# Four layers of linear attention: GpSimd sums the two turned parts of the first tile's q, so that its output is one product, and one turned q of the second tile moves ahead of kv's mask

## The chip, the cores and the metric

The kernel runs on one Trainium2 chip, on all 8 of its cores. Each core takes one of the 8 sequences of the input (256 tokens by 128 features, float32) and computes its whole output; the cores exchange nothing. The metric is device time in microseconds (us) of the slowest core.

The engines are named as in the profile: PE is TensorE's matmul, PEld its load of the stationary operand, DVE is VectorE, ACT is ScalarE, POOL is GpSimd. Each has its own queue, worked off in order, and waits on semaphores for the others.

## The reference, cut to what matters

The program is a chain of four blocks, each followed by a residual sum and a layer norm: a gated mix, a mixture of experts, a block of two convolutions with **four layers of linear attention** and a feed-forward part, and a feed-forward part with ternary weights. The change lies in the attention layers:

```python
def linear_attention(x, Wq, bq, Wk, bk, Wv, bv, g, bb):
    q = gelu(x @ Wq + bq) + 0.21
    k = gelu(x @ Wk + bk) + 0.21
    v = x @ Wv + bv
    q_r = rope(q)                    # x * cos + swapped(x) * sin
    k_r = rope(k)
    # 16 heads of 8 features
    kmean = mean(k over tokens)
    z = 1.0 / (q . kmean + 1e-06)    # one number for each token and head
    kv = (k_r^T v) / n               # within each head
    out = (q_r kv) * z
    return layernorm(out + x, g, bb)
```

## The kernel before, in words

The 256 tokens are two tiles, t = 0 and 1, of 128 tokens. The four layers (i = 0 to 3) are unrolled; the text counts them as the first to the fourth. k and v are held with tokens on the partitions. q is made turned, features on the partitions and tokens along the free axis, so that a tile of q can be PE's stationary operand as it stands. The second term of rope needs q with neighbouring features swapped; since those lie on partitions, a second product with swapped weights makes it (`qsg`).

Each engine's order is written out by hand. One layer, from the normed input of the layer before:

- PE: for each tile the mean of k (line 651) and the two q products (line 656, `bank` 2 and 7); then k_r by v in three products into one bank: the first tile as one product of `kr0` (line 661), the second as two, of its cos part `kc` (line 664) and its sin part `ks` (line 666); then the denominators: a constant part (line 670) and `qg` by `kmh` for each tile (line 674). Then, for each tile, the output: `qc` by `kvm` (line 680) and `qs` by `kvm` (line 681) into one bank, and a transpose of the layer's input `hF` (line 684) into another. Then work for the next layer: weights with the norm's gain folded in (lines 576 and 581), the transposed sums (line 587), k and v of the next layer (line 593), and after the norm the transposes of `xhat` (line 368).
- ACT: `qg` and `qsg` (gelu) of the first tile, then of the second (all line 939), then `hF` (line 943), then in each layer one cast of 1024 columns of the last block's weights (line 830), then copies of PE's transposes (line 884).
- DVE: `kc` and `ks` of the first tile (lines 1234 and 1236), v of both tiles (line 1202), `kc` and `ks` of the second tile, `kmh` twice (line 1253), `qc` and `qs` of the first tile (`turned_q`, line 1243), then `kvm`, which is the bank of k_r by v times the head mask (line 1259), `qc` and `qs` of the second tile (line 1243), z (line 1263), then output times z (`divided`, line 1269), plus the input (`with_h`, line 1276), and the norm (lines 332, 338, 345) of both tiles, staggered.
- POOL: `kr0` = `kc` + `ks` of the first tile (line 1430), then the power -1/2 of the variance of each tile (line 362).

`turned_q(t, part)` waits for ACT's tile and multiplies (q + 0.21) by cos (part 0, into `qc`) or by sin (part 1, into `qs`), both inputs from SBUF. `Steps` turns names into semaphore counts: each engine has one semaphore for each layer, and `after("q0", 1)` is the count once the second of the two steps named `q0` is done.

PE works a float32 product off in two passes, so the profile shows each product as two weight loads and two matmuls: the 16 of line 680 are 2 tiles x 2 passes x 4 layers. In the profile `qc`, `qs`, `kc`, `ks` and `kvm` carry those names, `kr0` is kr, and `kv_p` and the other weights that share its storage are named expert.

Of the kernel before, what the change touches and what calls it, by code (L numbers as in the profile page):

```python
# [15 lines left out]
ALU = mybir.AluOpType  # L16
# [3 lines left out]
P = 128  # L20
CORES, N, D = 8, 256, 128
T = N // P
# [3 lines left out]
L = 4  # L26
# [84 lines left out]
def norm_steps(before=(), ends=("apply",), order=abreast):  # L111

    return [(f"{n}{t}", 1) for n, t in order((*before, "stats", "aggr"))] + [(f"{n}{t}", 1) for t in range(T) for n in ends]
# [12 lines left out]
def build(nc, a, out):  # L126
    ctx = ExitStack()
    with ctx:
        def sb(name, shape, dt=F32):
            return ctx.enter_context(nc.sbuf_tensor(name, shape, dt))  # L130

        def sem(name):
            return ctx.enter_context(nc.semaphore(name))
# [24 lines left out]
        def tile(t):  # L158
            return slice(t * P, (t + 1) * P)
# [63 lines left out]
        def in_slots(slot, *shape):  # L223
# [18 lines left out]
        qc = sb("qc", [P, N])  # L242
        qs = sb("qs", [P, N])
        kmh = sb("kmh", [P, HEADS])
        kr0 = sb("kr0", [P, D])
        kvm = sb("kvm", [P, D])
        z = sb("z", [P, T * HEADS])

# [53 lines left out]
        att_act = [Steps(sem(f"att_act{i}"), ("q0", 1), ("qsw0", 1), ("q1", 1), ("qsw1", 1), ("hF", 1),  # L302
                         *handed_act(i + 1)) for i in range(L)]
        att_vec = [Steps(sem(f"att_vec{i}"), ("turned0", 2), ("v0", 1), ("v1", 1), ("turned1", 2), ("kmh", 1), ("kmh_eps", 1),
                         ("q0", 2), ("kvm", 1), ("q1", 2), ("z", 1), *norm_steps(before=("oz", "sum"), order=staggered,
                                                           ends=("apply", "k") if i + 1 < L else ("apply",))) for i in range(L)]
        att_pool = [Steps(sem(f"att_pool{i}"), ("kr0", 1), ("rstd", T)) for i in range(L)]
        ffn_pe = Steps(sem("ffn_pe"), ("up", T * FC), ("down", T), ("T", T))
        ffn_act = Steps(sem("ffn_act"), ("gelu", T * FC))

# [46 lines left out]
        def norm_power(pool, steps, vec, tag=""):  # L357

            n = T // steps.count[tag + "rstd"]
            for t in range(0, T, n):  # L360
                pool.wait_ge(vec.sem, vec.after(f"{tag}aggr{t + n - 1}"))
                nc.gpsimd.tensor_tensor(rs[:, t:t + n], mv[:, 1, t:t + n], minus_half[:, 0:n], ALU.pow).then_inc(steps.sem, 1)  # L362
# [37 lines left out]
        o_bank, h_bank = q_bank, turn_bank  # L400
# [44 lines left out]
        def _(pe):  # L445
# [19 lines left out]
            for t in range(T):  # L465
# [3 lines left out]
                                      start=(t == 0), stop=(t == T - 1))  # L469
# [101 lines left out]
            def kv_weights(i):  # L571

                pe.wait_ge(set_pool.sem, set_pool.after("centred"))
                pe.wait_ge(kv_scaled, 2 * i + 1)
                nc.tensor.matmul(kv_w_bank[i][:, 0:2 * D], centred[:], gain_w[:, i, :], start=True, stop=True)

            def kv_biases(i):

                pe.wait_ge(kv_biased, i + 1)  # L580
                nc.tensor.matmul(kv_w_bank[i][:, 2 * D:4 * D], ones[:], shift_w[:, i, :], start=True, stop=True).then_inc(kv_made, 1)  # L581
# [37 lines left out]
            for n in range(len(C1_PE)):  # L619
                for k in range(TAPS):  # L620
                    mm = nc.tensor.matmul(conv_bank[n][:, 0:N], diag1[:, n * TAPS + k, :], x2F[:, k:k + N],  # L621
                                          start=(k == 0), stop=(k == TAPS - 1))
# [3 lines left out]
            for n, (j, k) in enumerate(PE2):  # L626
                pe.wait_ge(conv_act.sem, conv_act.after(f"gelu{j}"))
                for t in range(T):
                    nc.tensor.matmul(c2_bank[t][:, 0:D], c1F[:, j, t * P + k:t * P + k + P], diag2[:, n, :],  # L629
                                     start=(n == 0), stop=False)  # L630
# [14 lines left out]
            for i in range(L):  # L645
                m, act, vec, pool = att_pe[i], att_act[i], att_vec[i], att_pool[i]
                was_act = att_act[i - 1] if i else conv_act
                pe.wait_ge(q_scaled, i + 1)
                for t in range(T):
                    pe.wait_ge(was_act.sem, was_act.after(f"k{t}"))  # L650
                    mm = nc.tensor.matmul(kmean, kg[:, t, :], mean_of[:, 0:1], start=(t == 0), stop=(t == T - 1))
                    if t == T - 1:
                        mm.then_inc(m.sem, 1)
                    pe.wait_ge(was_act.sem, was_act.after(f"nF{t}"))
                    for n in range(2):
                        mm = nc.tensor.matmul(q_bank[t][:, tile(n)], q_w[:, i, tile(n)], nF[:, tile(t)], start=True, stop=True)  # L656
                    mm.then_inc(m.sem, 1)

                pe.wait_ge(pool.sem, pool.after("kr0"))
                pe.wait_ge(vec.sem, vec.after("v0"))  # L660
                nc.tensor.matmul(kvm_bank[:, 0:D], kr0[:], kv_p[:, 0, D:2 * D], start=True, stop=False)
                pe.wait_ge(vec.sem, vec.after("v1"))
                pe.wait_ge(vec.sem, vec.after("turned1", 0))
                nc.tensor.matmul(kvm_bank[:, 0:D], kc[:, 1, :], kv_p[:, 1, D:2 * D], start=False, stop=False)
                pe.wait_ge(vec.sem, vec.after("turned1", 1))
                nc.tensor.matmul(kvm_bank[:, 0:D], ks[:, 1, :], kv_p[:, 1, D:2 * D], start=False, stop=True).then_inc(m.sem, 1)

                pe.wait_ge(set_pool.sem, set_pool.after("c21"))
                pe.wait_ge(vec.sem, vec.after("kmh_eps"))
                nc.tensor.matmul(den.rearrange("p (t h) -> p t h", t=T), c21[:], kmh_eps[:].unsqueeze(1).to_broadcast([P, T, HEADS]),  # L670
                                 start=True, stop=False)
                for t in range(T):
                    pe.wait_ge(act.sem, act.after(f"q{t}"))
                    mm = nc.tensor.matmul(den[:, t * HEADS:(t + 1) * HEADS], qg[:, tile(t)], kmh[:], start=False, stop=(t == T - 1))
                mm.then_inc(m.sem, 1)

                pe.wait_ge(vec.sem, vec.after("kvm"))
                for t in range(T):
                    pe.wait_ge(vec.sem, vec.after(f"q{t}", 1))
                    nc.tensor.matmul(o_bank[t][:, 0:D], qc[:, tile(t)], kvm[:], start=True, stop=False)  # L680
                    nc.tensor.matmul(o_bank[t][:, 0:D], qs[:, tile(t)], kvm[:], start=False, stop=True).then_inc(m.sem, 1)  # L681

                    pe.wait_ge(act.sem, act.after("hF"))
                    nc.tensor.transpose(h_bank[t][:, tile(t)], hF[:, tile(t)], ident).then_inc(m.sem, 1)

                if i + 2 < L:
                    kv_weights(i + 2)
                    early_kv(i + 1, m, act, vec, lambda: kv_biases(i + 2))
                elif i + 1 < L:
                    stay_warm(kvm_bank, 2)  # L690
                    early_kv(i + 1, m, act, vec, lambda: stay_warm(kvm_bank, 2))
                else:
                    stay_warm(kvm_bank, 6)

                    pe.wait_ge(vec.sem, vec.after("z"))
                    pe.wait_ge(tern_hi, 1)
                    for t in range(T):
                        mm = nc.tensor.matmul(down_bank[t][:, 0:D], blank[:, 0:P], blank[:, 0:D], start=True, stop=True)
                    mm.then_inc(down_blank, 1)
                turn(pe, m, xhat, turn_bank, vec, warm=q_bank[0])  # L700
# [3 lines left out]
            for t in range(T):  # L704
                pe.wait_ge(was_act.sem, was_act.after("lastF", t))
                for c in range(FC):
                    n = t * FC + c
                    if n >= len(up1_bank):
                        pe.wait_ge(ffn_act.sem, ffn_act.after("gelu", n - len(up1_bank)))
                    nc.tensor.matmul(up1_bank[n % len(up1_bank)][:, 0:P], fw1[:, c * P:(c + 1) * P], hF[:, tile(t)],  # L710
                                     start=True, stop=True).then_inc(ffn_pe.sem, 1)
# [266 lines left out]
        def _(dve):  # L978
# [3 lines left out]
            m = mix_vec  # L982
# [182 lines left out]
            m = conv_vec  # L1165
# [50 lines left out]
            def conv_summed(t):  # L1216
# [3 lines left out]
                      order=staggered)  # L1220
# [3 lines left out]
            for i in range(L):  # L1224
                m, pe, act = att_vec[i], att_pe[i], att_act[i]
# [13 lines left out]
                def turned_q(t, part):  # L1239

                    dst, src, at, by = ((qc, qg, "q", "cosF"), (qs, qsg, "qsw", "sinF"))[part]
                    dve.wait_ge(act.sem, act.after(f"{at}{t}"))
                    nc.vector.scalar_tensor_tensor(out=dst[:, tile(t)], in0=src[:, tile(t)], scalar=0.21, in1=late[:, LATE[by]][:, tile(t)],
                                                   op0=ALU.add, op1=ALU.mult).then_inc(m.sem, 1)
# [10 lines left out]
                turned_q(0, 0)  # L1255
                turned_q(0, 1)

                dve.wait_ge(pe.sem, pe.after("kvm"))
                nc.vector.tensor_tensor(kvm[:], kvm_bank[:, 0:D], late[:, LATE["headmask"]], ALU.mult).then_inc(m.sem, 1)
                turned_q(1, 0)  # L1260
                turned_q(1, 1)
                dve.wait_ge(pe.sem, pe.after("den"))
                nc.vector.reciprocal(z[:], den).then_inc(m.sem, 1)
# [9 lines left out]
                def with_h(t):  # L1273
# [5 lines left out]
                          order=staggered)  # L1279
# [18 lines left out]
            m = ffn_vec  # L1298
# [30 lines left out]
            m = ter_vec  # L1329
# [33 lines left out]
        def _(pool):  # L1363
# [63 lines left out]
            for i in range(L):  # L1427
                m = att_pool[i]
                pool.wait_ge(att_vec[i].sem, att_vec[i].after("turned0", 1))
                nc.gpsimd.tensor_tensor(kr0[:], kc[:, 0, :], ks[:, 0, :], ALU.add).then_inc(m.sem, 1)  # L1430
                norm_power(pool, m, att_vec[i])

            norm_power(pool, ffn_pool, ffn_vec, "i")
# [90 lines left out]
```

## Time and profile before

| | us |
|---|---|
| median of 3 runs (lowest, highest) | 122.39 (122.33, 122.45) |
| the profiled execution, its own time | 122.31 |
| its span on the slowest core (core 1) | 120.4 |
| spans of the eight cores | 119.2 to 120.4 |
| one attention layer, from one `kvm` to the next | 6.57 |

| engine | busy us | share of the span |
|---|---|---|
| PE | 112.8 | 94% |
| PEld | 106.9 | 89% |
| DVE | 87.7 | 73% |
| ACT | 75.1 | 62% |
| POOL | 40.9 | 34% |

The span runs from the first to the last instruction; the time of a run has some 1.9 us around it. Mean granted clock of TensorE was 0.994 to 1.000 of full speed on the eight cores. A busy PE is not PE at its peak, since matmuls are pipelined and their ends are modelled; the spans on POOL are rough. In a timeline a row gives start, length, engine, line, operation, written tile<-read tiles, shapes, count, and in brackets the idle time of the engine before it and what ended that. Matmuls overlap: two passes that start 0.11 us apart, each 0.275 us long, show as one row of 0.39 us.

### The profile page before, as it was taken

The numbers are of one execution on the slowest core, as the hardware profiler recorded it, in microseconds if no ns is written. First come the engines' busy times: TensorE is split into PE (matmuls) and PEld (weight loads), VectorE is DVE, ScalarE is ACT, GpSimd is POOL, SyncE is SP. The second block draws the span as 40 slices with busy tenths as digits, with TensorE's granted clock in tenths as the row PEclk, the third lists the DMA queues.
The fourth block names the chain that finished last, engine by engine and source line by source line (L and its number), as shares of the span: only waits on it lengthen the run. The fifth ranks groups of instructions, "written<-read, shape, count | busy, mean of one in ns | idle before, by whom it ended". The sixth has DMA issues, their size and how long they took to land.

```text
span 120.4 us, 2595 instructions; the slowest of 8 cores (119.2 to 120.4 us)
## 1 busy us (share of the span) xinstructions
PE 112.8 (94%) x874; PEld 106.9 (89%) x874; DVE 87.7 (73%) x299; ACT 75.1 (62%) x190; POOL 40.9 (34%) x67
## 2 busy tenths in 40 slices
PE   6997899999999999989998999999998997999970
PEld 6996899999999999979995979899897996999970
DVE  2047577444899799968858989898988896999132
ACT  4234884967757699758983857576573913873320
POOL 7052468727459360024745131130503060000011
PEclk9999999999999999999999999999999999999998
DMA  3899999984799994000000000000000000000001
GB/s 108 167 304 301 312 336 343 293 255 177 220 378 356 314 329 155 0 0 3 0 8 0 3 0 0 0 5 0 3 0 0 5 0 0 0 0 5 0 0 44
DMA packets 2895, 13.32 MB, mean 111 GB/s; under 512 B 321, under 2 KB 1089, under 8 KB 2498
## 3 DMA queue, kind: packets, MB, share of 16 engines
q1 hardware_dynamic: 2882, 13.15, 34.6%
q8 instruction: 7, 0.11, 0.4%
q14 instruction: 6, 0.05, 0.2%
HBM read 13.02 MB, written 0.13 MB: 109 GB/s over the span
## 4 chain that ended last, share of the span: by engine, by line
PE 83%; DVE 7%; POOL 3%; issue 2%; ACT 1%; POOLq 1%
PE bank L485 12%; PE bank L374 10%; PE bank L379 10%; PE bank L375 10%; PE bank L384 4%; PE bank L621 4%; PE bank L656 4%; PE bank L368 3%; PE bank L593 3%; PE bank L629 3%; POOL rs L362 2%; PE bank L680 2%; PE bank L710 2%; PE bank L681 1%; PE bank L581 1%
## 5 line engine op out<-in xcount | busy, mean ns | idle before, releaser
L362 POOL TENSOR_TENSOR rs<-mv,minus_half 128x1 f32<-128x1 f32 (+1 forms) x18 | 10.2, 577 | 51.2 <-DVE mv L338 51.2
L1388 POOL TENSOR_TENSOR w1lo<-expert,w1hi 128x512 fp32r<-128x512 f32 x14 | 17.9, 1294 | 12.7 <-ACT w1hi L785 12.7
L1142 DVE SCALAR_TENSOR_TENSOR p<-bank,router,g 128x256 f32<-128x256 f32 x32 | 15.3, 477 | 8.7 <-ACT g L855 6.5
L855 ACT ACTIVATE g<-bank,router 128x256 f32<-128x256 f32 x32 | 15.1, 473 | 8.5 <-PE bank L379 7.7
L374 PE MATMUL bank<-x1hi,w1hi 128*128 128x256 f32 x60 | 19.5, 325 | 0.0
L485 PE MATMUL bank<-expert,p 128*128 128x128 f32 x128 | 19.4, 275 | 0.0
L379 PE MATMUL bank<-x1lo,w1hi 128*128 128x256 f32 x64 | 17.5, 281 | 0.0
L485 PEld LDWEIGHTS bank<-expert,p 128*128 128x128 f32 x128 | 16.9, 190 | 0.4 <-ACT bank L822 0.2
L375 PE MATMUL bank<-x1hi,w1lo 128*128 128x256 f32 x60 | 16.7, 279 | 0.0
L384 PE MATMUL bank<-mean_of 128*128 128x128 f32 (+1 forms) x94 | 13.9, 291 | 1.0 <-POOL st L1368 1.0
L384 PEld LDWEIGHTS bank<-mean_of 128*128 128x128 f32 x94 | 12.9, 208 | 1.2 <-POOL st L1368 1.0
L379 PEld LDWEIGHTS bank<-x1lo,w1hi 128*128 128x128 f32 x64 | 11.8, 188 | 0.0
L374 PEld LDWEIGHTS bank<-x1hi,w1hi 128*128 128x128 f32 x60 | 11.4, 190 | 0.1
L375 PEld LDWEIGHTS bank<-x1hi,w1lo 128*128 128x128 f32 x60 | 11.4, 190 | 0.0
L785 ACT CAST w1hi<-expert 128x512 fp32r<-128x512 f32 x16 | 9.7, 611 | 2.1 <-DMA expert<-in_expert 2.1
L374 PE MATMUL bank<-w1hi,thi 128*128 128x256 f32 x32 | 8.3, 276 | 0.0
L375 PE MATMUL bank<-w1hi,tlo 128*128 128x256 f32 x32 | 8.2, 276 | 0.0
L379 PE MATMUL bank<-w1lo,thi 128*128 128x256 f32 x32 | 6.9, 276 | 0.0
L975 ACT ACTIVATE p<-bank,late 128x256 f32<-128x256 f32 x8 | 3.8, 476 | 4.6 <-PE bank L379 4.6
L374 PEld LDWEIGHTS bank<-w1hi,thi 128*128 128x128 f32 x32 | 6.0, 188 | 0.0
L375 PEld LDWEIGHTS bank<-w1hi,tlo 128*128 128x128 f32 x32 | 6.0, 188 | 0.0
L1285 DVE TENSOR_TENSOR tlo<-tern,thi 128x1024 fp32r<-128x1024 f32 x5 | 5.9, 1217 | 0.0
(219 smaller groups left out, 281.7 us busy)
## 6 DMA issues: line engine op xcount, KB each, us to landing
expert<-in_expert SPq DMA_DIRECT2D x6, 768.0 KB, 9.2
tern<-in_tern SPq DMA_DIRECT2D x1, 2816.0 KB, 19.3
att_w<-in_att_w SPq DMA_DIRECT2D x1, 1536.0 KB, 9.5
late<-in_late SPq DMA_DIRECT2D x1, 1087.5 KB, 16.4
expert<-in_expert SPq DMA_DIRECT2D x2, 512.0 KB, 7.8
expert<-in_expert SPq DMA_DIRECT2D x2, 256.0 KB, 9.3
e_b<-in_e_b SPq DMA_DIRECT2D x1, 384.0 KB, 10.8
router<-in_router SPq DMA_DIRECT2D x1, 233.0 KB, 7.0
```

What stands on the lines that cost most here:

```text
L362: nc.gpsimd.tensor_tensor(rs[:, t:t + n], mv[:, 1, t:t + n], minus_half[:, 0:n], ALU.pow).then_inc(steps.sem, 1)
L374: nc.tensor.matmul(dst, whi, xhi, start=start, stop=False)
L375: nc.tensor.matmul(dst, wlo, xhi, start=False, stop=False)
L379: return nc.tensor.matmul(dst, whi, xlo, start=False, stop=stop)
L384: nc.tensor.matmul(dst[:, 0:width], mean_of[:], mean_of[:, 0:width], start=True, stop=True)
L485: mm = nc.tensor.matmul(y_bank[e][t], p[:, e % 2, j, tile(t)], expert[:, e % SLOTS, at:at + D], start=False, stop=(j == FC - 1 and (t == T ...
L621: mm = nc.tensor.matmul(conv_bank[n][:, 0:N], diag1[:, n * TAPS + k, :], x2F[:, k:k + N], start=(k == 0), stop=(k == TAPS - 1))
L785: nc.scalar.copy(w1hi[:, e % W1SETS, half], expert[:, e % SLOTS, EXPERT["w1"]][:, half]).then_inc(w1_hi, 1)
L855: nc.scalar.activation(g[:, s % 2, :], gate_bank[s % 2][:, 0:N], ACT.Gelu_apprx_tanh, bias=router[:, at:at + 1]).then_inc(moe_gelu, 1)
L1142: nc.vector.scalar_tensor_tensor(out=p[:, e % 2, j, :], in0=up_bank[s % 2][:, 0:N], scalar=router[:, at:at + 1], in1=g[:, s % 2, :], op0=A ...
L1285: nc.vector.tensor_tensor(tlo[:, tern_cut(n)], tern[:, tern_cut(n)], thi[:, tern_cut(n)].bitcast(F32), ALU.subtract).then_inc(tern_lo, 1)
L1388: nc.gpsimd.tensor_tensor(w1lo[:, e % W1SETS, half], expert[:, e % SLOTS, EXPERT["w1"]][:, half], w1hi[:, e % W1SETS, half].bitcast(F32), ...
```

## The change

GpSimd gets one more sum in each layer, `qr0` = `qc` + `qs` of the first tile, behind `kr0`. PE's output of the first tile becomes one product, of `qr0` by `kvm`, where it was two; it waits for `qr0` in place of DVE's second turned q. The second tile keeps its two products. On DVE the cos part of the second tile's q comes ahead of `kvm`; the sin part stays behind it.

```diff
+        qr0 = sb("qr0", [P, P])
...
-                         ("q0", 2), ("kvm", 1), ("q1", 2), ("z", 1), *norm_steps(...
+                         ("q0", 2), ("q1a", 1), ("kvm", 1), ("q1b", 1), ("z", 1), *norm_steps(...
...
-        att_pool = [Steps(sem(f"att_pool{i}"), ("kr0", 1), ("rstd", T)) for i in range(L)]
+        att_pool = [Steps(sem(f"att_pool{i}"), ("kr0", 1), ("qr0", 1), ("rstd", T)) for i in range(L)]
...
                 pe.wait_ge(vec.sem, vec.after("kvm"))
                 for t in range(T):
-                    pe.wait_ge(vec.sem, vec.after(f"q{t}", 1))
-                    nc.tensor.matmul(o_bank[t][:, 0:D], qc[:, tile(t)], kvm[:], start=True, stop=False)
-                    nc.tensor.matmul(o_bank[t][:, 0:D], qs[:, tile(t)], kvm[:], start=False, stop=True).then_inc(m.sem, 1)
+                    if t == 0:
+                        pe.wait_ge(pool.sem, pool.after("qr0"))
+                        nc.tensor.matmul(o_bank[t][:, 0:D], qr0[:], kvm[:], start=True, stop=True).then_inc(m.sem, 1)
+                    else:
+                        pe.wait_ge(vec.sem, vec.after("q1b"))
+                        nc.tensor.matmul(o_bank[t][:, 0:D], qc[:, tile(t)], kvm[:], start=True, stop=False)
+                        nc.tensor.matmul(o_bank[t][:, 0:D], qs[:, tile(t)], kvm[:], start=False, stop=True).then_inc(m.sem, 1)
...
                 turned_q(0, 0)
                 turned_q(0, 1)
 
+                turned_q(1, 0)
                 dve.wait_ge(pe.sem, pe.after("kvm"))
                 nc.vector.tensor_tensor(kvm[:], kvm_bank[:, 0:D], late[:, LATE["headmask"]], ALU.mult).then_inc(m.sem, 1)
-                turned_q(1, 0)
                 turned_q(1, 1)
...
                 nc.gpsimd.tensor_tensor(kr0[:], kc[:, 0, :], ks[:, 0, :], ALU.add).then_inc(m.sem, 1)
+                pool.wait_ge(att_vec[i].sem, att_vec[i].after("q0", 1))
+                nc.gpsimd.tensor_tensor(qr0[:], qc[:, tile(0)], qs[:, tile(0)], ALU.add).then_inc(m.sem, 1)
                 norm_power(pool, m, att_vec[i])
```

## Rows read from the trace of the kernel before

**Rows 1.** The page's chain that ended last, shares by engine.

```profile
PE 83%; DVE 7%; POOL 3%; issue 2%; ACT 1%; POOLq 1%
```

**Rows 2.** The chain within the second layer: start us, us, what.

```profile
75.68 0.32 PE bank L680 x2
76.00 0.22 PE bank L681 x2
```

**Rows 3.** Timeline of the second layer, 72.5 to 79.4 us, all engines.

```profile
73.00 0.28 DVE L1236 SCALAR_TENSOR_TENSOR ks<-kg,late 128x128 f32<-128x128 f32 x1
...
73.36 0.46 POOL L1430 TENSOR_TENSOR kr<-kc,ks 128x128 f32<-128x128 f32 x1 [1.12 <-DVE ks L1236]
...
73.72 0.28 DVE L1234 SCALAR_TENSOR_TENSOR kc<-kg,late 128x128 f32<-128x128 f32 x1
...
74.47 0.37 ACT L939 ACTIVATE qg<-bank,q_bias 128x128 f32<-128x128 f32 x1
...
74.63 0.28 DVE L1243 SCALAR_TENSOR_TENSOR qs<-qsg,late 128x128 f32<-128x128 f32 x1
74.72 0.39 PE L666 MATMUL bank<-expert,ks 128*128 128x128 f32 x2
...
74.98 0.60 ACT L943 ACTIVATE hF<-nF,late 128x256 f32<-128x256 f32 x1
...
75.08 0.60 PE L674 MATMUL bank<-kmh,qg 128*128 128x16 f32 x4
75.14 0.29 DVE L1259 TENSOR_TENSOR kvm<-bank,late 128x128 f32<-128x128 f32 x1 [0.23 <-PE bank L666]
...
75.50 0.30 PEld L680 LDWEIGHTS bank<-kvm,qc 128*128 128x128 f32 x2
...
75.55 0.28 DVE L1243 SCALAR_TENSOR_TENSOR qs<-qsg,late 128x128 f32<-128x128 f32 x1
...
75.75 0.35 DVE L1263 RECIPROCAL z<-bank 128x32 f32<-128x32 f32 x1
75.83 0.39 PE L681 MATMUL bank<-kvm,qs 128*128 128x128 f32 x2
...
76.33 0.29 DVE L1269 TENSOR_TENSOR sum_t<-bank,z 128x128 f32<-128x128 f32 x1 [0.22 <-PE bank L684]
...
76.65 0.29 DVE L1276 TENSOR_TENSOR sum_t<-sum_t,bank 128x128 f32<-128x128 f32 x1
...
77.46 0.27 ACT L884 COPY expert<-bank 128x128 f32<-128x128 f32 x1 [0.95 <-PE bank L587]
...
77.74 1.06 POOL L362 TENSOR_TENSOR rs<-mv,minus_half 128x1 f32<-128x1 f32 x2 [3.92 <-DVE mv L338]
```

**Rows 4.** Timeline of the first layer, 67.7 to 70.5 us.

```profile
68.15 0.28 DVE L1243 SCALAR_TENSOR_TENSOR qs<-qsg,late 128x128 f32<-128x128 f32 x1
...
68.93 0.30 PEld L680 LDWEIGHTS bank<-kvm,qc 128*128 128x128 f32 x2
...
69.76 0.29 DVE L1269 TENSOR_TENSOR sum_t<-bank,z 128x128 f32<-128x128 f32 x1 [0.23 <-PE bank L684]
```

**Rows 5.** Line 1430 on its own: duration ns min/median/max, first and last start.

```profile
L1430 POOL TENSOR_TENSOR kr<-kc,ks x4: 456/456/458, 66.9 to 86.5; 128x128 f32<-128x128 f32 x4
```

**Rows 6.** DVE and POOL side by side at 65 and 98 us, with usual lengths.

```profile
65.32 0.73 POOL L1423 TENSOR_TENSOR x2b_t<-x_t,late 128x256 f32<-128x256 f32 x1
65.44 0.69 DVE L345 TENSOR_SCALAR xhat<-sum_t,mv,rs 128x128 f32<-128x128 f32 x1
L345 DVE TENSOR_SCALAR xhat<-sum_t,mv,rs x10: 334/347/689, 64.9 to 92.0; 128x128 f32<-128x128 f32 x10
98.11 0.35 DVE L1314 SCALAR_TENSOR_TENSOR sum_t<-xhat,rs,x2b_t 128x128 f32<-128x128 f32 x1
98.19 0.68 POOL L362 TENSOR_TENSOR rs<-mv,minus_half 128x1 f32<-128x1 f32 x1 [0.35 <-DVE mv L338]
L362 POOL TENSOR_TENSOR rs<-mv,minus_half x18: 547/548/720, 10.2 to 117.5; 128x1 f32<-128x1 f32 x16, 128x2 f32<-128x2 f32 x2
```

More of the change, by code:

```diff
@@ L304, in build @@
         att_vec = [Steps(sem(f"att_vec{i}"), ("turned0", 2), ("v0", 1), ("v1", 1), ("turned1", 2), ("kmh", 1), ("kmh_eps", 1),
-                         ("q0", 2), ("kvm", 1), ("q1", 2), ("z", 1), *norm_steps(before=("oz", "sum"), order=staggered,
+                         ("q0", 2), ("q1a", 1), ("kvm", 1), ("q1b", 1), ("z", 1), *norm_steps(before=("oz", "sum"), order=staggered,
                                                            ends=("apply", "k") if i + 1 < L else ("apply",))) for i in range(L)]
-        att_pool = [Steps(sem(f"att_pool{i}"), ("kr0", 1), ("rstd", T)) for i in range(L)]
+        att_pool = [Steps(sem(f"att_pool{i}"), ("kr0", 1), ("qr0", 1), ("rstd", T)) for i in range(L)]
         ffn_pe = Steps(sem("ffn_pe"), ("up", T * FC), ("down", T), ("T", T))
```

## The prediction

> **What bounds the kernel now.** I read the page's chain first: PE holds 83% of it [rows 1], so the question for any edit is whether it moves PE's stream or what PE waits for. Then the chain within one attention layer: there the two products of the first tile's output stand one behind the other, 0.32 and 0.22 us [rows 2], and the second tile's output comes behind them. Then the timeline of that layer [rows 3]. The reader is to see two things in it. First, PE loads weights without a gap from the denominators (line 674) into the output (line 680 at 75.50); each pass takes a slot of 0.11 us (two passes in 0.22). `kvm` ends at 75.14 + 0.29 = 75.43, 0.07 ahead of the load at 75.50, so it comes just in time. Second, DVE then idles 0.22 until 76.33, with z done since 75.75 + 0.35 = 76.10, waiting for PE's output of the first tile. From there on DVE is what leads: times z, plus input, norm, POOL's power, and the next layer's transposes. So the output of the first tile is on the path. The four layers are alike to 0.01 us in this stretch, but for the first, where the load at 68.93 comes 0.78 behind the start of the last turned q of tile 0 (68.15) [rows 4], against 0.87 in the second (74.63 to 75.50) and as much in the other two.
>
> **PE, removed.** One float32 product in each layer, two passes: 0.22 us [rows 2] of PE's stream, ahead of the release of line 1269. That is the most that the edit can give in a layer, 0.88 in all.
>
> **PE, new wait.** The load at 75.50 now needs `qr0` as well as `kvm`. Behind it in PE's queue stand the transpose of `hF`, the second tile's output and all work for the next layer, so whatever `qr0` is late delays everything. Its arrival, second layer [rows 3]: the last turned q of tile 0 ends at 74.63 + 0.28 = 74.91. POOL starts 0.08 later, as it did for `kr0` (73.28 to 73.36): 74.99. The sum is of `kr0`'s form and shape, 0.456 us in all four layers [rows 5]: 75.45. From POOL's end to PE's load no row shows a wait that counts; I take 0.06, the nearest being 0.07 from `kvm`'s end to its load, with 0.03 (PE to DVE, line 666 ending at 75.11 and `kvm` at 75.14) and 0.15 as ends. That is 75.51 undisturbed, 0.01 late.
>
> **POOL beside DVE.** The new sum runs while DVE turns the second tile's q, with two SBUF inputs, and the trace shows that such neighbours can hurt [rows 6]. A scaling on DVE that usually takes 0.347 took 0.69 when it started under a 256-wide sum on POOL: it ended at 66.13, 0.08 behind POOL's end. A power on POOL, usually 0.548, took 0.68 when it started at 98.19 under DVE's two-input line 1314, which ended at 98.46: POOL ended 0.41 behind that, so 0.548 - 0.41 = 0.14 of its start-up lay hidden under the DVE instruction. But `kc` of tile 1, two SBUF inputs, started at 73.72 under `kr0` (until 73.82) and took its usual 0.28 [rows 3]: the last 0.1 of a POOL sum blocks nothing. Applied here: the moved turned q starts when ACT's `qg` is there, 74.47 + 0.37 + 0.04 = 74.88, and ends at 75.16. POOL's sum then ends 0.456 - 0.14 = 0.32 behind that at the earliest, 75.48 in place of 75.45. With 0.06 that is a load at 75.54: a stall of 0.04 and a gain of 0.22 - 0.04 = 0.18 in the second, third and fourth layers. In the first layer [rows 4]: turned q done 68.43, POOL 68.51 to 68.97 (the moved turned q ends at 68.63, which would allow 68.95), load 69.03 for 68.93, stall 0.10, gain 0.12. The sum is 0.12 + 3 x 0.18 = 0.66 us.
>
> The Trainium skill (SBUF — State Buffer, "Who interferes with whom") puts it more strictly: the port pair that VectorE and GpSimd share is an exclusive lock, held for the whole instruction, and the loser fully blocks. It speaks against this change, and the rows on the scaling and the power agree with it in kind; read strictly, it would leave about 0.12 us of the 0.66, which is the first rival.
>
> **DVE, moved.** The turned q goes into the idle 0.23 ahead of `kvm` [rows 3]. It starts at 74.88; a turned q gives the engine free after 0.20 (75.55 to 75.75), so at 75.08, and `kvm` is released by PE at 75.14: cost nothing, with 0.06 to spare. Were that cover gone, `kvm` and with it PE's load would be late by up to 0.20 in each layer. Behind `kvm` the other turned q now starts at 75.35 for 75.55. If it is blocked by POOL's sum, it ends 0.08 behind POOL, 75.56, before the 75.63 at which it ends anyway; the second tile's output needs it near 75.87. z could go at 75.55, but waits for the denominators (75.08 + 0.60 = 75.68, plus 0.04): 75.72 for 75.75. So z ends at 76.07 and allows line 1269 from 76.10 on, 0.23 before 76.33; the new 76.15 is behind that, so z does not bind.
>
> **What is late next.** The transpose of `hF` needs ACT's line 943, done at 75.58, and comes after 75.76: covered. `with_h`, the second tile and the norm follow line 1269 at their spacing. POOL's power waits 3.92 us for DVE, ACT's copy at 77.46 waits 0.95 for PE [rows 3], so neither holds the end, and POOL's queue is empty between. Nothing there is a transfer: the change issues no DMA. All of the later blocks wait on the fourth layer's output, so the gain should reach the end.
>
> **The forecast.** 122.31 - 0.66 = 121.65 for the profiled execution; the median shown is 0.08 above that execution, so 121.73, and I say 121.7. The case's own range: at the low end the full 0.88, 121.5; at the high end 0.15 from POOL to PE in place of 0.06, which takes 0.09 x 4 = 0.36 of the 0.66, 122.1.
>
> **Rival 1, the lock held from end to end.** POOL gets nothing until the moved turned q ends, 75.16, then takes its whole 0.456: 75.62, load 75.68, stall 0.18, gain 0.04. In the first layer the moved turned q runs from 68.15 + 0.20 = 68.35 to 68.63, so 69.09 and a load at 69.15: stall 0.22, gain 0. Together 0.12, time 122.27. For it: the scaling that doubled. Against it: the hidden 0.14 of the power, and `kc` under `kr0`. Chance 0.11.
>
> **Rival 2, line 1269 is held by z.** Line 681's second pass is modelled to end at 75.83 + 0.39 = 76.22, yet line 1269 starts 0.11 later, where `kvm` followed PE by 0.03. If something in z's result holds it, only the 0.03 by which z moves is gained, 4 x 0.03 = 0.12, time 122.27. Against: DVE's own results are followed within 0.03 elsewhere (76.62 to 76.65). Chance 0.07.
>
> **Rival 3, slower: POOL loses to both turned q.** If POOL's sum has not begun to read when the second turned q starts at 75.35, that one goes first and ends at 75.63; POOL then ends at 76.09 and PE loads at 76.15, 0.65 late. Less the 0.22, that is 0.43 in each layer, 1.7 us, 124.1. It decides where POOL's start-up is 0.2 us longer than `kr0`'s, since 75.16 leaves 0.19 until 75.35. Against: 0.456 in all four instances of `kr0`, and the undisturbed kvm between the two, which reads one input from PSUM, as line 1202 does beside `kr0`. Chance 0.08.
>
> **How the numbers follow.** The forecast's case keeps 0.74. A measurement of this kernel tells about 0.2%, 0.25 us, from no change. Faster by more takes the forecast's case and a share of 0.02 of the first two rivals, where they give more than worked out: 0.76. Within it is the rest of these, 0.16. Slower is 0.08. The range goes from 121.45, the full 0.88 with 0.06 for the spread of the runs, to 122.35, which takes in the two rivals of 122.27; left out are the slower rival and the edges of the others.
>
> **What the profile would show.** Right: line 680 starts its first load 0.03 to 0.10 later against the denominators than before, once in the first tile; line 1269 starts about 0.60 behind the load; `qr0` lasts 0.46 to 0.50; the layer's period falls from 6.57 to about 6.39. The first rival shows `qr0` at 0.6 and PE idle on it for 0.18; the second PE early and line 1269 where it was; the third `qr0` at over 0.9. The forecast is wrong if `kvm` moves behind 75.14 in its layer, or if PE waits for `qr0` for over 0.2.

## The result and the profile after

The changed kernel takes 121.84 us (median of 13 runs, 121.48 to 122.05) against 122.33 for the kernel before on the same chip. The ratio is 0.9959, 95% interval 0.9949 to 0.9968, so 0.50 us less (0.39 to 0.62). The forecast was 121.7, with a sum of 0.66 us.

The page's chain of the kernel after, shares by engine, beside [rows 1]:

```profile
PE 81%; DVE 10%; POOL 3%; issue 2%; ACT 1%; POOLq 1%
```

PE gives up two hundredths of the chain and DVE takes three. The second layer in the timeline of the kernel after, the rows that answer to [rows 3]. The line numbers are a few higher (1243 is 1248, `kvm`'s 1259 is 1265, z's 1263 is 1268, 1269 is 1274, the first tile's 680 is 682), and qr is `qr0`:

```profile
74.14 0.37 ACT L944 ACTIVATE qg<-bank,q_bias 128x128 f32<-128x128 f32 x1
...
74.29 0.29 DVE L1248 SCALAR_TENSOR_TENSOR qs<-qsg,late 128x128 f32<-128x128 f32 x1
...
74.54 0.29 DVE L1248 SCALAR_TENSOR_TENSOR qc<-qg,late 128x128 f32<-128x128 f32 x1
...
74.67 0.48 POOL L1437 TENSOR_TENSOR qr<-qc,qs 128x128 f32<-128x128 f32 x1 [1.17 <-DVE qs L1248]
...
74.75 0.60 PE L675 MATMUL bank<-kmh,qg 128*128 128x16 f32 x4
74.81 0.29 DVE L1265 TENSOR_TENSOR kvm<-bank,late 128x128 f32<-128x128 f32 x1
...
75.26 0.30 PEld L682 LDWEIGHTS bank<-kvm,qr 128*128 128x128 f32 x2
...
75.39 0.36 DVE L1268 RECIPROCAL z<-bank 128x32 f32<-128x32 f32 x1
...
75.86 0.29 DVE L1274 TENSOR_TENSOR sum_t<-bank,z 128x128 f32<-128x128 f32 x1
```

Count from the start of the last turned q of tile 0 (74.63 before, 74.29 after). `kvm` starts at +0.51 before and +0.52 after: it did not move. Line 1269 starts at +1.70 before and line 1274 at +1.57 after: 0.13 gained. The load of the first tile's output comes at +0.87 before and +0.97 after: 0.10 late, of the 0.22 us that the product took. In the first layer line 1274 gained 0.08 (from +1.61 [rows 4] to +1.53). From one `kvm` to the next it now takes 6.48, 6.43 and 6.44 us, where it took 6.57; the forecast had 6.39.

One measure serves for all that follows. On each of the eight cores I took the time from the first layer's `kvm` to the fourth layer's line 1269 (the first tile's output times z), and from there to the end. It hardly depends on the core:

| kernel | `kvm` 1 to line 1269 of layer 4 (lowest, highest core) | from there to the end |
|---|---|---|
| before | 20.90 (20.89, 20.90) | 30.97 |
| after | 20.40 (20.39, 20.41) | 30.98 |

So the whole 0.50 us lies within the attention layers and none is lost behind them.

### The profile page after: what moved, and what is told of

The parts are those of the page before. It is cut to its first block, busy times and chain, and to the rows that moved or that the text cites. A ratio compares the mean times of both kernels' runs of the same rounds, so it can differ in the third digit from the quotient of the medians.

```text
span 119.8 us, 2583 instructions; the slowest of 8 cores (118.9 to 119.8 us)
## 1 busy us (share of the span) xinstructions
PE 112.1 (94%) x866; PEld 106.1 (89%) x866; DVE 88.1 (74%) x299; ACT 75.2 (63%) x190; POOL 42.8 (36%) x71
## 4 chain that ended last, share of the span: by engine, by line
PE 81%; DVE 10%; POOL 3%; issue 2%; ACT 1%; POOLq 1%
PE bank L486 12%; PE bank L375 10%; PE bank L380 10%; PE bank L376 10%; PE bank L385 4%; PE bank L622 4%; PE bank L657 3%; PE bank L594 3%; PE bank L630 3%; POOL rs L363 2%; PE bank L369 2%; PE bank L715 2%; PE bank L582 1%; PE bank L577 1%; DVE st L333 1%
```

## The experiments

In this table "attention" is the first of the two measures, a mean over the eight cores, "tail" the second. The ratios are to the kernel before, measured on the same chip.

| run | ratio (95% interval) | attention | tail |
|---|---|---|---|
| e1_move_only | 1.0004 (0.9992 to 1.0015) | 21.06 | 30.97 |
| e8_move_one_wait | 1.0002 (0.9993 to 1.0011) | 20.90 | 30.98 |
| e2_sum_only | 0.9948 (0.9931 to 0.9964) | 20.31 | 30.97 |
| e3_no_sum | 0.9906 (0.9888 to 0.9924) | 20.01 | 30.96 |
| e5_dve_sum | 0.9938 (0.9921 to 0.9956) | 20.20 | 30.99 |
| e6_swap | 0.9952 (0.9939 to 0.9965) | 20.20 | 30.98 |
| e7_swap_sum_only | 0.9928 (0.9914 to 0.9943) | 20.24 | 30.99 |
| e12_change_again | 0.9956 (0.9943 to 0.9970) | 20.40 | 30.98 |
| e13_swap_again | 0.9943 (0.9926 to 0.9960) | 20.20 | 30.96 |
| e4_late | 0.9992 (0.9981 to 1.0003) | 20.48 | 31.33 |
| e11_pad16 | 0.9984 (0.9974 to 0.9995) | 20.40 | 31.35 |
| e9_later | 1.0047 (1.0030 to 1.0063) | 21.31 | 30.97 |

### The move alone

e1_move_only, against the kernel before (the step names changed to fit):

```diff
                 for t in range(T):
-                    pe.wait_ge(vec.sem, vec.after(f"q{t}", 1))
+                    pe.wait_ge(vec.sem, vec.after("q1b" if t else "kvm"))
...
                 turned_q(0, 1)
 
+                turned_q(1, 0)
                 dve.wait_ge(pe.sem, pe.after("kvm"))
...
-                turned_q(1, 0)
                 turned_q(1, 1)
```

> The kernel before with the cos part of the second tile's q ahead of kvm, and nothing else; the first tile keeps its two products. Theory (the gain is PE's removed product less the lateness of qr0): the moved turned q fills DVE's idle 0.23 us, kvm stays, line 1269 still waits for PE; the ratio to before is 0.999 to 1.001. Rival (the move is what gives, by an earlier z or an earlier second tile): a ratio of 0.998 or less, with line 1269 starting 0.05 us or more earlier against the last turned q of tile 0.

The ratio met it, but the trace did not: its attention part is 0.16 us longer than before, 0.04 in each layer. The second layer's `kvm` and load in its timeline:

```profile
75.36 0.29 DVE L1260 TENSOR_TENSOR kvm<-bank,late 128x128 f32<-128x128 f32 x1
...
75.77 0.30 PEld L680 LDWEIGHTS bank<-kvm,qc 128*128 128x128 f32 x2
```

`kvm` ends at 75.65 and the load follows 0.12 behind, where it was 0.07 before [rows 3]. `kvm` itself still starts at +0.51, so the moved turned q had not delayed it; something between `kvm` and PE had.
```profile
L679 PEldq EVENT_SEMAPHORE  x1: 51/51/51, 75.0 to 75.0; - x1
```

```profile
L679 PEldq EVENT_SEMAPHORE  x1: 51/51/51, 75.7 to 75.7; - x1
```

It lasts 51 ns. In the kernel before it was for the turned q and was over at 75.00, half a microsecond ahead of the load; in e1 it was my second wait for `kvm`, which ends last: it ran from 75.69 to 75.74, between the end of `kvm` and the load. The Trainium skill (Perfetto Trace Analysis, "Identifying Dependency Chains") says that an instruction which waits on several engines may have such wait instructions inserted ahead of it; the trace agrees, also for two waits on one engine as here, and what one costs is measured. e8 tests it, by leaving out the doubled wait:

```diff
-                    pe.wait_ge(vec.sem, vec.after("q1b" if t else "kvm"))
+                    if t:
+                        pe.wait_ge(vec.sem, vec.after("q1b"))
```

> As e1_move_only, but with one wait for kvm ahead of the first tile's output where e1 had the same wait twice. Theory (the wait in an instruction of its own costs 0.05): from kvm's end to the load 0.07 again, as before the change, the layer lasts 6.57 and the ratio is 0.999 to 1.0. Rival (the moved turned q itself delays what PE reads): still 0.12 and 6.61.

```profile
75.24 0.29 DVE L1261 TENSOR_TENSOR kvm<-bank,late 128x128 f32<-128x128 f32 x1
...
75.60 0.30 PEld L681 LDWEIGHTS bank<-kvm,qc 128*128 128x128 f32 x2
```

`kvm` ends at 75.53 and the load follows by 0.07, the instruction of its own is gone from the trace, and the attention part is 20.90, that of the kernel before. So the move alone gives and costs nothing, and a wait in an instruction of its own costs 0.05 us where it ends last.

### The sum alone

e2_sum_only is the changed kernel with both turned q of the second tile behind `kvm`:

```diff
-                turned_q(1, 0)
                 dve.wait_ge(pe.sem, pe.after("kvm"))
                 nc.vector.tensor_tensor(kvm[:], ...
+                turned_q(1, 0)
                 turned_q(1, 1)
```

> The changed kernel with both turned q of the second tile behind kvm again. Theory (the 0.483 us of qr0 against kr0's 0.456 are the wait for the moved turned q to leave the shared inputs): qr0 is back at 0.456 in all layers, the load of the first tile's output comes 0.03 earlier in three layers, z starts 0.03 later; time between 0.1 us under and the same as the changed kernel, 121.7 to 121.85. Rival (the move is needed, since the second tile's q is late otherwise): the second tile's first load waits for the sine part, and the time is 0.2 us or more above the changed kernel.

The lengths of `qr0` in all layers (ns, min/median/max), in the kernel after and then in this one:

```profile
L1437 POOL TENSOR_TENSOR qr<-qc,qs x4: 453/483/483, 68.3 to 87.5; 128x128 f32<-128x128 f32 x4
```

```profile
L1437 POOL TENSOR_TENSOR qr<-qc,qs x4: 455/456/457, 68.6 to 87.9; 128x128 f32<-128x128 f32 x4
75.05 0.46 POOL L1437 TENSOR_TENSOR qr<-qc,qs 128x128 f32<-128x128 f32 x1 [1.17 <-DVE qs L1248]
...
75.62 0.30 PEld L682 LDWEIGHTS bank<-kvm,qr 128*128 128x128 f32 x2
```

With the moved turned q beside it the sum takes 0.483, without it 0.456. Those 0.027 us in three layers are 0.08 of the 0.09 by which the attention part is shorter (20.31 for 20.40). By the trace the sum alone does all that the change does, and the move costs it a little; the ratios, 0.9948 and 0.9959, have intervals that overlap. That the second tile needed the move is refuted. POOL ends at 75.51 and PE loads 0.11 behind.

### The ceiling

e3_no_sum:

```diff
-                        pe.wait_ge(pool.sem, pool.after("qr0"))
-                        nc.tensor.matmul(o_bank[t][:, 0:D], qr0[:], kvm[:], start=True, stop=True).then_inc(m.sem, 1)
+                        nc.tensor.matmul(o_bank[t][:, 0:D], qc[:, tile(0)], kvm[:], start=True, stop=True).then_inc(m.sem, 1)
...
-                pool.wait_ge(att_vec[i].sem, att_vec[i].after("q0", 1))
-                nc.gpsimd.tensor_tensor(qr0[:], qc[:, tile(0)], qs[:, tile(0)], ALU.add).then_inc(m.sem, 1)
```

> The changed kernel without qr0: the first tile's output is the one product of qc alone, so the sine part of rope is left out for that tile, and POOL does no second sum. It shows what one product gives with nothing to wait for. Theory (qr0 reaches PE 0.11 us late in each layer): the first load comes 0.11 earlier, then z limits line 1269 (75.75 + 0.03 in the second layer, against 75.86), so 0.08 us less in each layer: 121.84 - 0.32 = 121.5. Rival (PE would not load earlier, kvm or the denominators hold it): 121.8.

```profile
74.96 0.29 DVE L1264 TENSOR_TENSOR kvm<-bank,late 128x128 f32<-128x128 f32 x1
...
75.32 0.30 PEld L681 LDWEIGHTS bank<-kvm,qc 128*128 128x128 f32 x2
...
75.54 0.36 DVE L1267 RECIPROCAL z<-bank 128x32 f32<-128x32 f32 x1
...
75.93 0.29 DVE L1273 TENSOR_TENSOR sum_t<-bank,z 128x128 f32<-128x128 f32 x1
```

With nothing to wait for but `kvm`, the load follows it by 0.07 and the attention part is 20.01: 0.89 us under the kernel before, the full four times 0.22. So the changed kernel's 0.50 is 0.89 less 0.39 for the lateness of `qr0`. z and PE now end nearly together. z ends at 75.54 + 0.36 = 75.90, and the line that waits for it starts 0.035 behind in every layer, as in e5 below, where z is clearly last; it starts 0.61 behind the load, where the kernel after has 0.60 (75.26 to 75.86). So z holds it by 0.01. The ratio says more, 0.9906, 1.15 us (0.93 to 1.37), than the 0.89 that the attention part accounts for; the 0.04 below the interval stay open.

### What PE's wait costs

e6_swap, against the changed kernel:

```diff
-                pe.wait_ge(vec.sem, vec.after("kvm"))
                 for t in range(T):
                     if t == 0:
                         pe.wait_ge(pool.sem, pool.after("qr0"))
+                        pe.wait_ge(vec.sem, vec.after("kvm"))
```

> The changed kernel with its two waits ahead of the first tile's output exchanged: the one for qr0 is written first, the one for kvm second. In the built program one of the two stands in an instruction of its own in PE's queue and the other is carried by the product; the exchange makes the product carry the wait for qr0, which ends last. Theory (a wait in an instruction of its own costs PE 0.05 us once it ends last): from qr0's end to the load 0.06 in place of 0.11, 0.05 x 4 = 0.2 us less than the changed kernel, a ratio to before of 0.994 to 0.995. Rival (0.11 is what a signal from POOL to PE takes): still 0.11, ratio 0.996.

```profile
74.87 0.49 POOL L1437 TENSOR_TENSOR qr<-qc,qs 128x128 f32<-128x128 f32 x1 [1.18 <-DVE qs L1248]
...
75.01 0.29 DVE L1265 TENSOR_TENSOR kvm<-bank,late 128x128 f32<-128x128 f32 x1
...
75.42 0.30 PEld L682 LDWEIGHTS bank<-kvm,qr 128*128 128x128 f32 x2
```

POOL ends at 75.36 and the load follows by 0.06. The attention part is 20.20, four times 0.05 less than 20.40. The instruction of its own is now the wait for `kvm`, and in this layer it is what the load comes behind: `kvm` ends at 75.30, and the load follows it by 0.12, as in e1. Only in the first layer is `kvm` early enough (0.15 ahead of the load) to be out of the way, and there the load follows POOL by 0.05. That is the length of the signal from POOL to PE's load when the product carries the wait. The first ratio, 0.9952, could not tell that from the changed kernel, so both ran once more on one chip.

> The changed kernel once more, on the chip of the next one: the ratio to before of 0.996 again.

> e6_swap once more, beside the changed kernel on one chip: by the theory 0.2 us or 0.0016 less than it, 0.994 to 0.995; by the rival (the trace's 0.05 us in a layer is not in the time) the same as it.

The trace says the same again, 20.40 and 20.20. The ratios are 0.9956 and 0.9943: in the forecast order, 0.0013 apart, with intervals that overlap. The 0.2 us is shown by two traces each; by the times alone it is only likely.

e7_swap_sum_only has both edits, that of e6 and that of e2.

> The same exchange, and both turned q of the second tile behind kvm. Theory: qr0 lasts 0.456 and PE follows within 0.06, so its load could come 0.03 earlier than with the exchange alone, but z waits for one more turned q and then limits line 1269: within 0.1 us of the exchange alone, ratio 0.994. Rival (z does not limit): a further 0.12 us less, ratio 0.993.

```profile
74.91 0.46 POOL L1437 TENSOR_TENSOR qr<-qc,qs 128x128 f32<-128x128 f32 x1 [1.17 <-DVE qs L1248]
75.05 0.29 DVE L1264 TENSOR_TENSOR kvm<-bank,late 128x128 f32<-128x128 f32 x1 [0.22 <-PE bank L667]
...
75.46 0.30 PEld L682 LDWEIGHTS bank<-kvm,qr 128*128 128x128 f32 x2
...
75.66 0.35 DVE L1268 RECIPROCAL z<-bank 128x32 f32<-128x32 f32 x1
...
76.06 0.29 DVE L1274 TENSOR_TENSOR sum_t<-bank,z 128x128 f32<-128x128 f32 x1
```

Its attention part is 20.24, within 0.04 of the exchange alone as forecast, but for another reason than the theory's. The sum is short again and ends at 75.36, +0.82, where it was +0.86 in e6; yet the load comes at +0.92 in both. It is 0.10 behind POOL and 0.12 behind the end of `kvm` (75.35): the wait for `kvm`, in its own instruction, holds it in the second to fourth layers, and so the shorter sum gives nothing. z ends at 76.01, and line 1274 starts 0.04 behind it and 0.60 behind the load; so z comes close, but it is still PE that holds that line. Its ratio, 0.9928, is the lowest that a whole kernel reached; the trace puts it level with e6, and the intervals of the two overlap.

### The sum on DVE

e5_dve_sum, against the changed kernel: POOL's sum and PE's wait for it are taken out, both turned q stand behind `kvm`, and DVE gets:

```diff
                 turned_q(0, 1)
+                dve.wait_ge(m.sem, m.after("q0", 1))
+                nc.vector.tensor_tensor(qr0[:], qc[:, tile(0)], qs[:, tile(0)], ALU.add).then_inc(m.sem, 1)
```

> The sum on DVE in place of POOL, in DVE's idle time ahead of kvm, and both turned q of the second tile behind kvm. The sum waits for the last turned q of tile 0 (74.58 in the second layer of the changed kernel), starts at 74.61 and gives the engine free at 74.81, when kvm is due. Theory: the load comes 0.11 earlier than with POOL, z starts 0.03 later and now limits line 1269 at 75.81 in place of 75.86: 0.05 us in each layer, 121.84 - 0.2 = 121.6. Rival (kvm is pushed back, or the second tile's q is late and holds the norm): 121.9 or more.

```profile
74.62 0.28 DVE L1247 SCALAR_TENSOR_TENSOR qs<-qsg,late 128x128 f32<-128x128 f32 x1
...
74.94 0.29 DVE L1262 TENSOR_TENSOR qr<-qc,qs 128x128 f32<-128x128 f32 x1
...
75.14 0.28 DVE L1265 TENSOR_TENSOR kvm<-bank,late 128x128 f32<-128x128 f32 x1
...
75.48 0.30 PEld L681 LDWEIGHTS bank<-kvm,qr 128*128 128x128 f32 x2
...
75.75 0.35 DVE L1269 RECIPROCAL z<-bank 128x32 f32<-128x32 f32 x1
...
76.13 0.29 DVE L1275 TENSOR_TENSOR sum_t<-bank,z 128x128 f32<-128x128 f32 x1
```

It fits the gap, `kvm` stays at +0.52, the load comes right behind `kvm`, and now z is last: 75.75 + 0.35 = 76.10, and line 1275 starts 0.03 behind. The attention part is 20.20. In the first layer there was no gap of that size: its `kvm` slipped from +0.42 to +0.52 (68.15 to 68.57 before, 68.22 to 68.74 here), which lies ahead of the first measure. With it the trace has 0.70 - 0.10 = 0.60 us for this kernel. The time, 0.76 us under the kernel before (0.54 to 0.97), fits both that and the theory's 121.6, which is 0.73.

### A later sum, and a surprise on the way

e4_late, against the changed kernel:

```diff
+        pad0 = sb("pad0", [P, 4])
...
+                nc.gpsimd.memset(pad0[:], 0.0)
                 nc.gpsimd.tensor_tensor(qr0[:], qc[:, tile(0)], qs[:, tile(0)], ALU.add).then_inc(m.sem, 1)
```

> The changed kernel with a memset of 128x4 on POOL between the wait and the sum (0.10 us each on its own), which nothing else needs. Theory (qr0 is what PE waits for in each layer): load and line 1269 come 0.10 later, the time is 0.4 us above the changed kernel, ratio 0.999. Rival (z or kvm holds the end, qr0 has slack): ratio 0.996.

Its ratio seems to agree, and for the wrong reason. The attention part grew by 0.08 only: in the second layer the memset starts 0.04 sooner than the sum had (at +0.34 for +0.38), and the sum 0.03 later (74.99, or +0.40, for +0.37). The sum then takes 0.456 again in place of 0.483, so that it ends only 0.01 later, and 0.04 in the first layer. The other 0.35 is in the tail. Two runs separate them. e9_later is e4 with a memset of 256 columns, in a buffer of 1024 bytes:

> As e4_late, but the memset ahead of the sum is 128x256 (0.3 us on its own in place of 0.10; in e4 the short one started 0.06 earlier than the sum would have and delayed it by 0.02 only). The buffer is 1024 bytes wide in place of 16. Theory (PE waits for qr0, one for one): sum, load and line 1269 come 0.2 later in each layer, 0.8 us in four, so 0.3 us slower than the kernel before, ratio 1.002 to 1.004. Rival (something else is late by then, the delay is hidden): ratio 0.998 or less. After the attention layers the time is again that of the changed kernel, 30.98 us from the last layer's line 1269 to the end, if e4's 0.35 us more there came from where its buffer put the later ones.

```profile
75.04 0.31 POOL L1438 MEMSET pad<- 128x256 f32 x1 [1.15 <-DVE qs L1249]
...
75.31 0.46 POOL L1439 TENSOR_TENSOR qr<-qc,qs 128x128 f32<-128x128 f32 x1
75.41 0.50 DVE L1249 SCALAR_TENSOR_TENSOR qs<-qsg,late 128x128 f32<-128x128 f32 x1
75.84 0.34 DVE L1269 RECIPROCAL z<-bank 128x32 f32<-128x32 f32 x1
75.88 0.30 PEld L683 LDWEIGHTS bank<-kvm,qr 128*128 128x128 f32 x2 [0.23 <-issue]
```

The last turned q of tile 0 started at 74.70, so the load comes at +1.18 in place of +0.97: 0.21 later, and 0.26 in the first layer. The attention part is 0.91 longer than the changed kernel's. The kernel is slower than before. From this an estimate of where the change turns to a loss: with the sum 0.12 later than it is (0.50 over four layers). The second turned q here, which usually takes 0.28, takes 0.50: it starts 0.10 behind POOL's sum and ends 0.15 behind it. In the first layer of the kernel after it starts 0.28 behind the sum (68.54 for 68.27), takes 0.32, and again ends 0.15 behind it.

e11_pad16 is the changed kernel with e4's unused buffer alone:

```diff
+        pad0 = sb("pad0", [P, 4])
```

> The changed kernel with e4's buffer of 16 bytes declared at the same place, and no instruction that uses it: it moves the buffers declared behind it, the last block's weights among them, by 32 bytes of each partition. Theory (e4's slower last block, where matmuls of 256 columns started 0.117 us apart in place of 0.1135, comes from these addresses): the attention layers as in the changed kernel, 0.35 us more behind them, ratio 0.999. Rival (it came from POOL's further instruction, or from that chip): ratio 0.996.

Attention 20.40, tail 31.35: the whole excess of the tail (0.35 in e4, 0.37 here) comes from a buffer that nothing uses. Matmuls of 256 columns in the last block, in the timeline of the kernel after and then of e11:

```profile
106.83 0.28 PE L375 MATMUL bank<-w1hi,thi 128*128 128x256 f32 x1
...
107.85 0.28 PE L375 MATMUL bank<-w1hi,thi 128*128 128x256 f32 x1
```

```profile
106.95 0.28 PE L376 MATMUL bank<-w1hi,thi 128*128 128x256 f32 x1
...
108.00 0.28 PE L376 MATMUL bank<-w1hi,thi 128*128 128x256 f32 x1
```

Both pairs are nine matmuls apart: 1.02 us against 1.05, so 0.1133 and 0.1167 each, with a granted clock of 1.00 in both.

## Why the prediction was right, and where its sum was off

**The path** was right. PE held line 1269, the product ahead of it was worth its full 0.22 us (e3: 0.89 in four layers), and what was gained there reached the end (tail 30.97 before, 30.98 after).

```profile
L681 PEldq EVENT_SEMAPHORE  x1: 51/51/51, 75.2 to 75.2; - x1
```

The forecast had no row for that: in the kernel before, the wait in that place is for something long done (75.00, shown with e1). Four times 0.05 is 0.20, and 0.66 - 0.20 = 0.46, against 0.50 measured. The 0.04 left is in the first term, **PE, removed**: line 1269 followed the load by 0.826 before and line 1274 follows it by 0.597, so a layer gained 0.229 there and not 0.22. By the late `qr0` two of the forecast's signs failed: the layer's period is 6.43 to 6.48, not 6.39, and in the first layer the load comes 0.14 later against the denominators than before, where the forecast had 0.03 to 0.10 (in the others it is 0.09).

**POOL beside DVE** held in size. The start 0.08 behind the turned q is 0.08, the 0.03 us longer sum was forecast from [rows 6] and measured (0.483), with its cause shown by e2. The Trainium skill (SBUF — State Buffer, "Who interferes with whom") calls the shared pair an exclusive lock held for the whole instruction. That the loser waits agrees: the second turned q took 0.50 for 0.28 in e9. But read strictly it would have the sum begin only when the turned q ends, 74.54 + 0.29 = 74.83, and end at 75.29; it ended at 75.15, 0.31 behind the turned q by the nanoseconds (75.148 and 74.836). The measurement decides: the first 0.14 of POOL's sum (0.456 - 0.31) runs beside a DVE instruction with two SBUF inputs. e4 fits: there the sum starts 0.13 ahead of the moved turned q's end, and takes its plain 0.456. For the turned q behind the sum the forecast took an end 0.08 behind POOL's; where it is delayed, it ends 0.15 behind (e9 and the first layer of the kernel after). That cost nothing here.

**DVE, moved**, cost nothing, as forecast (e8: 20.90), but it also gave nothing and was not needed: the sum alone is 0.09 faster in the trace (e2). The forecast priced the move at nothing and never asked whether the change would be better without it.

**z** did not bind: it ended at 75.75, line 1274 started at 75.86. Its start was forecast to move by 0.03 and did (from +1.121 to +1.094).

**The rivals.** The first, a lock from end to end, falls with the 0.483; the time lies 0.4 us below what it gave. The second, z holding line 1269, falls since that line moved by 0.13 and z by 0.03. The third, a sum later than the second turned q, needs `qr0` to be held until the second turned q starts (75.35, or +0.72); its sum started at +0.37. e9 shows the loss that a late sum brings: one for one once it is last.

## What to carry to other kernels

Where two waits stand ahead of one instruction, find in the built program which of them the instruction itself carries, and give it the one that ends last: here that is worth 0.05 us each time, 0.2 of 122 us for exchanging two lines. The other wait, now on its own, then sets how far that goes: the load comes no sooner than 0.12 behind the end of what that one waits for (`kvm` in e6 and e7). A product taken from a saturated PE counts in full only if its new operand is ready when the old ones were; subtract the lateness, including the step from one engine to the next, layer by layer. And a change of two parts is worth running as each part alone: one of these two gave nothing.

## What was not expected of the hardware

- A wait in an instruction of its own in PE's queue, when it ends last, delays the load by 0.05 us: 0.12 for 0.07 behind `kvm` (e1, e8), 0.11 for 0.06 behind POOL (after, e6; 0.05 in the first layer of e6). The instruction lasts 51 ns in every trace that has it.
- A buffer of 16 bytes that nothing uses made PE's matmuls of 256 columns in the last block start 0.1167 us apart for 0.1133, 0.35 and 0.37 us in all, on every core (e4, e11). In the built program it moves the later buffers by 32 bytes in each partition. With 1024 bytes in its place (e9) the tail is 30.97 again. Which operand's address matters, and by what rule, stays open.
- Line 1269 starts 0.11 behind the modelled end of PE's last pass for it, before (76.22 to 76.33) and after (75.75 to 75.86), where `kvm` follows PE by 0.03. It is the same distance from the load, 0.60, in the kernel after and in e9; its cause was not tried.
